# Last pass of two cross attentions: ten tiles summed on GpSimd instead of twelve, and the sums transposed ahead of the first output product

## The chip, the cores and the metric

The kernel runs on one core of a Trainium2 chip. The metric is the device time in microseconds (us) of that core for one execution. Five kinds of engine matter: TensorE (PE, with its weight loads shown apart as PEld), VectorE (DVE), ScalarE (ACT), GpSimd (POOL) and SyncE (SP), which issues the DMA loads.

## The reference, cut to what matters

A residual stream `x` of 128 tokens and width 512 goes through six stages. Each normalises `x` and adds its result back:

```
x = x + _L0_xattn_ref(_layernorm(x), ctx_4096, Wq, Wk, Wv, Wo)   # cross attention, 17 key tiles
x = x + _L0_attn_ref(_layernorm(x), ...)                         # latent attention
x = x + _L0_ffn_ref(_layernorm(x), ...)                          # experts
x = x + _L1_xattn_ref(_layernorm(x), ctx_4096, Wq, bq, Wkv, bkv, Wo, bo)   # cross attention, 16 key tiles
x = x + _L1_attn_ref(_layernorm(x), ...)                         # state space layer
x = x + _L1_ffn_ref(_layernorm(x), ...)
```

Both cross attentions have 32 heads of width 128 and 128 queries, and do

```
scores = jnp.einsum('bqhgd,bkhd->bhgqk', q, k) * scale
attn = softmax(scores)
out = jnp.einsum('bhgqk,bkhd->bqhgd', attn, v).reshape(b, q_len, 32 * 128)
return out @ Wo
```

In the first one the keys are 2048 context rows and the 128 latents (2176 rows, 17 tiles of 128), in the second the 2048 context rows (16 tiles).

## The kernel before, in words

A cross attention runs in eight passes, one for each group `g` of four heads. A tile of scores is 128 keys by 512 columns (four heads of 128 queries). For each tile of a pass:

- `SUB` (VectorE, L1044) subtracts the maximum, which stands in a PSUM bank, from the tile in SBUF.
- `EXP` (ScalarE, L909) takes the exponential in place.
- `PV` (TensorE, L812) multiplies it with the values and accumulates in a PSUM bank. The trace counts each float32 product as two matmuls.
- `SUM` (GpSimd, L1100 for the first tile of a pass, L1103 for the others) adds the tile to `total`, which stands in SBUF.

While a pass `g` does this, the scores of pass `g + 1` are computed; the last pass, `g = 7`, has no such work beside it, and its sums are split: GpSimd sums tiles 0 to `POOL_TILES - 1`, and VectorE the rest, into PSUM bank 0 (`ACC`, L1056). The first `ACC` adds two tiles that both stand in SBUF, each later one a tile in SBUF to the bank. `TOTAL` (L1061) adds GpSimd's `total` to the bank, and `ALL` (L1067) the last tile, and writes the sum to `top`.

The end of a cross attention is then this. `HOLD` (ScalarE, L930) copies the accumulated products to `heads`. `SUMT` (TensorE, L823) transposes the four 128 x 128 blocks of `top`, which waits for `ALL`. `INV` (VectorE, L1071 and L1074) sums over the keys and takes the reciprocal. `WO` j, j from 0 to 3 (TensorE, L834), multiplies the block of head j in `heads` with its part of the output weights, which waits for `HOLD`, and `XADD` j (VectorE, L1083) scales the result by the reciprocals and adds it to `x`. Each `XADD` waits for the one before it. `SUMT` and the four `WO` write to PSUM banks 5, 6 and 7 in turn, in the order in which they stand in the plan: the fourth and fifth of the five take the banks of the first and second again, and wait until VectorE has read these (`INV` reads the bank of `SUMT`, `XADD` j that of `WO` j).

What is behind the ends: after the first, TensorE goes on with L1185 and L1179 (products of the latent attention's weights, independent of `x`), while VectorE, GpSimd and VectorE again normalise `x` (L462 to L468), and TensorE transposes the result (L1251). The loads of `m_wo` (L1155) are released by the products of L1179. After the second end TensorE does eight matmuls on constants (L501) and the transposes of the normalised `x` (L506).

The order of the work is written out: `attention_plan` makes one list, and every engine walks it and takes its own entries in that order. Each engine runs its instructions in order, and a wait holds up all behind it on the same engine.

Of the kernel before, what the change touches and what calls it, by code (L numbers as in the profile page):

```python
# [80 lines left out]
SLOTS = 17  # L81
SCORE_BANKS = 2
OUT_BANKS, MAX_BANK, WORK_BANKS = (2, 3), 4, (5, 6, 7)
POOL_TILES = 12


def attention_plan(layer, tiles, per_kv, per_pair):
# [3 lines left out]
    def keys(c):  # L91
        return [("K", c)], [("KOUT", c)]

    def values(k, g):
        return [("V", k)], [("VOUT", k, g)]

    def both(pair):
        return pair[0] + pair[1]
# [4 lines left out]
    def boundary(g, h, leftover):  # L103

        more, old = h + 1 < GROUPS, g >= 0
        o = [("QA", h + 1)] if more else []
        o += ([("HOLD", g)] if old else []) + leftover
        o += [("SUMT", g), ("INV", g)] if old else []
        o += [("TURN", h), ("NEG", h)]
        o += [("QB", h + 1), ("QC", h + 1), ("QCOL", h + 1)] if more else []  # L110
        o += [("ROW", h)]
        o += [("QHI", h + 1)] if more else []
        o += [("SUB", h, 0)]
        o += [("WO", g, 0), ("WO", g, 1)] if old else []
        o += [("QLO", h + 1)] if more else []
        return o
# [8 lines left out]
    if layer == 0:  # L125
        plan = [("WK",), ("CTX", 0), ("WV",), ("K", 0), ("NORM",), ("KOUT", 0), ("CTX", 1), ("V", 0), ("XTURN",),
                ("XOUT",), ("VOUT", 0, -1), ("V", 1), ("TURNED",)]
# [8 lines left out]
    else:  # L136
        plan = [("WK",), ("WV",)] + both(keys(0)) + [("XTURN",), ("XOUT",)] + both(values(0, -1)) + [("TURNED",)]
# [7 lines left out]
    for g in range(GROUPS):  # L145
        h = g + 1
        ahead = h < GROUPS
        rounded = g in ROUNDED[layer]
        new_keys = ahead and h % per_kv == 0
        new_values = ahead and h % per_pair == 0  # L150
        next_values = list(range(value_steps)) if new_values else []
        delay = 3 if new_keys else 2
        for i in range(tiles + delay):
            k = i - delay
            scored = ahead and 0 <= k < tiles
            evictions = []
            if i == 8 and h + 1 < GROUPS and (h + 1) % per_pair == 0:
                plan += [("WV",)]
            if new_keys and i % 4 == 0 and i // 4 < chunks:
                fill, out = keys(i // 4)  # L160
                plan += fill
                evictions += out
            if next_values and (i in ROUNDED_VALUE_STEPS if rounded else i >= 3 and i % 2 == 1):
                fill, out = values(next_values.pop(0), g)
                plan += fill
                evictions += out
            if i == 14 and h + 1 < GROUPS and (h + 1) % per_kv == 0:
                plan += [("WK",)]
            if scored:
                plan += [("S", h, k)]  # L170
            if i < tiles:
                plan += [("EXP", g, i)]
            if rounded and 1 <= i <= tiles:
                plan += [("HI", g, i - 1)]
            if scored:
                plan += [("KEEP", h, k)]
            if i + 1 < tiles:
                plan += [("SUB", g, i + 1)]
            if (h in ROUNDED[1] if layer else g == 1) and i % 3 == 2 and i // 3 < chunks:
                plan += [("VHI", h, i // 3), ("VLO", h, i // 3)]  # L180
            if i == 1:
                plan += held_back
            if not ahead and POOL_TILES + 1 < i < tiles:
                plan += [("ACC", g, i - 1)]
            if not ahead and i == tiles:
                plan += [("TOTAL", g)]
            if scored:
                plan += [("MAX", h, k)]
            if 1 <= i <= tiles:
                plan += [("SUM", g, i - 1)] if ahead or i <= POOL_TILES else []  # L190
                plan += [("LO", g, i - 1)] if rounded else [("PV", g, i - 1)]
            if rounded and 3 <= i:
                plan += [("PV", g, i - 3)]
            if g and 1 <= i <= 4:
                plan += [("WO", g - 1, i - 1)] if i > 2 else []
                plan += [("XADD", g - 1, i - 1)]
            if i:
                plan += evictions
            else:
                held_back = evictions  # L200
        if ahead:
            plan += boundary(g, h, [e for k in next_values for e in both(values(k, g))])
        else:
            plan += [("HOLD", g), ("ALL", g), ("WO", g, 0), ("SUMT", g), ("INV", g), ("XADD", g, 0)]
            plan += [e for j in range(1, 4) for e in (("WO", g, j), ("XADD", g, j))]
    return plan

# [81 lines left out]
def build(nc, a, out):  # L289
# [15 lines left out]
    with ExitStack() as ctx:  # L305
        sems = {}

        def sem(name):

            name = SHARED.get(name, (name, 0))[0]  # L310
            if name not in sems:
                sems[name] = ctx.enter_context(nc.semaphore(name))
            return sems[name]
# [257 lines left out]
        def flat(ap):  # L571

            return ap.rearrange("p h n -> p (h n)")

        class Cross:
            def __init__(self, layer, before=None):
                self.layer = layer
                self.norm = (0, 3)[layer]
                self.tiles, self.per_kv, self.per_pair = ((17, 2, 4), (16, 1, 2))[layer]
                self.plan = attention_plan(layer, self.tiles, self.per_kv, self.per_pair)  # L580
                self.Wq, self.Wo = a[f"Wq{layer}"], a[f"Wo{layer}"]
                self.before = before.totals() if before else {}
                self.x_bank = {}
                items = sum(by * self.before.get(kind, 0) for kind, by in ITEMS.items())
                self.slot_before = [(items + RING - 1 - s) // RING for s in range(RING)]
# [350 lines left out]
            def dve(self, dve, early=None):  # L936
# [3 lines left out]
                def visit(e, t):  # L940
# [106 lines left out]
                    elif kind == "ACC":  # L1047
                        u = self.unit(e)
                        dve.wait_ge(self.sem("exps"), self.before.get("exps", 0) + u + 1)
                        if e[2] == POOL_TILES + 1:  # L1050
                            dve.wait_ge(self.sem("s_max"), t.at("s_max"))
# [95 lines left out]
        def mla_second_loads(sp):  # L1147

            sp.wait_ge(cross[0].sem("pv"), attended["pv"] - cross[0].tiles + 8)
            sp.wait_ge(cross[0].sem("sums"), attended["sums"] - POOL_TILES + 8)  # L1150
            sp.dma_start(flat(m_wqn[:]), a["m_wqn"]).then_inc(sem("m_wq_in"), 16)
# [1187 lines left out]
```

## Time and profile before

| | |
|---|---|
| time, median of 3 runs | 1178.96 us (1178.1 to 1180.19) |
| the profiled execution's own time | 1179.72 us |
| its span | 1177.9 us |
| TensorE busy | 1142.3 us, 97% of the span |
| VectorE busy | 748.1 us, 64% |
| ScalarE busy | 646.8 us, 55% |
| GpSimd busy | 551.0 us, 47% |
| mean granted TensorE clock | 0.991 of full |

The span is that of the instructions in the trace; the profiled execution's own time has 1.8 us around it. Busy shares are means over stages with different limits; the two ends of the cross attentions lie at about 378 to 397 us and 910 to 928 us from the span's start.

### The profile page before, as it was taken

To read this page: it belongs to the slowest core of one execution; us is meant where nothing else is said; L and a number is where in the kernel's file an instruction comes from. 1 tells how busy PE (TensorE), PEld (TensorE's weight loads), DVE (VectorE), ACT (ScalarE), POOL (GpSimd) and SP (SyncE) were. 2 spreads that over 40 slices of the span, in tenths; PEclk is the share of its full clock that TensorE was granted. 3 is DMA by queue.
4 is the path that set the end of the run, shared out by engine and by line. 5 is a ranking of instruction groups with operands and counts; after the bars stand their busy time and mean duration, and the time that the engine had idled before them with its cause. 6 is when DMAs were issued, how large, how long until landed. Compare 5 with 4: busy or idle time off the path is not lost.

```text
span 1177.9 us, 17410 instructions
## 1 busy us (share of the span) xinstructions
PE 1142.3 (97%) x5975; PEld 859.1 (73%) x5975; DVE 748.1 (64%) x1371; ACT 646.8 (55%) x1305; POOL 551.0 (47%) x453
## 2 busy tenths in 40 slices
PE   8999999999999898999999999999999989999998
PEld 6966768976664466796788689778965587877875
DVE  5376695457677583447645764575466587887784
ACT  5355564545555373236544645455444478887872
POOL 0054765745556200005673757367645445565561
PEclk9999999999999999999999999999999999999999
DMA  8012032022014763201202120212018297888820
GB/s 298 1 37 72 9 99 72 1 72 63 19 36 150 272 229 118 72 10 55 72 10 63 39 79 10 72 30 70 10 36 293 72 326 270 294 315 281 306 90 10
DMA packets 73328, 130.52 MB, mean 111 GB/s; under 512 B 6279, under 2 KB 17034, under 8 KB 72986
## 3 DMA queue, kind: packets, MB, share of 16 engines
q1 hardware_dynamic: 73242, 129.41, 32.7%
q8 instruction: 49, 0.80, 0.3%
q14 instruction: 37, 0.30, 0.1%
HBM read 129.07 MB, written 0.33 MB: 110 GB/s over the span
## 4 chain that ended last, share of the span: by engine, by line
PE 89%; DVE 5%; ACT 3%; issue 2%; DMA 1%; SPq 0%; POOL 0%; POOLq 0%; DVEq 0%; ACTq 0%
PE banks L812 14%; PE banks L516 14%; PE banks L517 14%; PE banks L518 14%; PE banks L1663 5%; PE banks L834 5%; PE banks L727 5%; PE banks L1720 4%; PE banks L1700 2%; PE banks L1685 1%; PE banks L1686 1%; PE banks L1690 1%; PE banks L1460 1%; PE banks L1477 1%; DVE s_conv L1989 1%
## 5 line engine op out<-in xcount | busy, mean ns | idle before, releaser
L1103 POOL TENSOR_TENSOR total<-total,scores 128x512 f32<-128x512 f32 x239 | 311.3, 1303 | 62.7 <-ACT scores L909 47.2
L1028 DVE TENSOR_TENSOR top<-top,banks 128x512 f32<-128x512 f32 x248 | 170.3, 687 | 212.9 <-ACT scores L904 210.2
L904 ACT ACTIVATE scores<-banks 128x512 f32<-128x512 f32 x264 | 157.2, 595 | 223.1 <-PE banks L518 216.2
L812 PE MATMUL banks<-scores,values 128*128 128x512 f32 x398 | 198.8, 593 | 2.5 <-ACT scores L909 2.5
L909 ACT ACTIVATE scores<-scores 128x512 f32<-128x512 f32 x264 | 165.2, 629 | 56.9 <-DVE scores L1044 54.0
L1044 DVE TENSOR_TENSOR scores<-scores,banks 128x512 f32<-128x512 f32 x264 | 176.2, 679 | 1.5 <-PE banks L786 1.5
L516 PE MATMUL banks<-q_hi,k_hi 128*128 128x512 f32 x264 | 156.9, 594 | 1.9 <-DVE q_lo L938 1.2
L1100 POOL COPY total<-scores 128x512 f32<-128x512 f32 x16 | 9.8, 612 | 236.4 <-ACT scores L909 236.4
L1948 POOL TENSOR_TENSOR gate_lo<-s_w,gate_hi 128x512 fp32r<-128x512 f32 x64 | 93.4, 1492 | 51.1 <-ACT gate_hi L1857 51.1
L516 PE MATMUL banks<-wv_hi,ctx_hi 128*128 128x256 f32 x392 | 112.6, 287 | 1.2 <-DVE wv_lo L938 1.2
L518 PE MATMUL banks<-wv_hi,ctx_lo 128*128 128x256 f32 x392 | 110.9, 283 | 0.0
L517 PE MATMUL banks<-wv_lo,ctx_hi 128*128 128x256 f32 x392 | 110.9, 283 | 0.0
L517 PE MATMUL banks<-q_lo,k_hi 128*128 128x512 f32 x264 | 104.1, 394 | 0.0
L812 PEld LDWEIGHTS banks<-scores,values 128*128 128x128 f32 x398 | 74.8, 189 | 39.3 <-issue 14.3
L518 PE MATMUL banks<-q_hi,k_lo 128*128 128x512 f32 x264 | 103.4, 392 | 0.0
L516 PE MATMUL banks<-ctx_hi,wk_hi 128*128 128x512 f32 (+1 forms) x208 | 93.5, 449 | 1.1 <-DVE ctx_lo L559 1.1
L516 PEld LDWEIGHTS banks<-q_hi,k_hi 128*128 128x128 f32 x264 | 49.9, 189 | 46.4 <-issue 30.7
L518 PE MATMUL banks<-ctx_hi,wk_lo 128*128 128x512 f32 (+1 forms) x208 | 79.6, 383 | 0.0
L517 PE MATMUL banks<-ctx_lo,wk_hi 128*128 128x512 f32 (+1 forms) x208 | 79.4, 382 | 0.0
L516 PEld LDWEIGHTS banks<-wv_hi,ctx_hi 128*128 128x128 f32 x392 | 74.9, 191 | 4.3 <-DVE wv_lo L938 1.6
L517 PEld LDWEIGHTS banks<-wv_lo,ctx_hi 128*128 128x128 f32 x392 | 75.0, 191 | 2.7 <-issue 1.0
L1663 PE MATMUL banks<-xlnT,s_w 128*128 128x128 f32 x640 | 75.8, 278 | 0.3 <-ACT xlnT L496 0.3
(302 smaller groups left out, 2185.4 us busy)
## 6 DMA issues: line engine op xcount, KB each, us to landing
s_w<-s_in SPq DMA_DIRECT2D x36, 1024.0 KB, 6.8
ring<-Wq SPq DMA_DIRECT2D x64, 256.0 KB, 4.3
ring<-Wo SPq DMA_DIRECT2D x64, 256.0 KB, 2.8
s_w<-s_out SPq DMA_DIRECT2D x16, 1024.0 KB, 5.7
m_wo<-m_wo SPq DMA_DIRECT2D x8, 1024.0 KB, 7.5
s_acum<-acum_rows SPq DMA_DIRECT2D x16, 512.0 KB, 6.6
e_w<-e_w SPq DMA_DIRECT2D x6, 1024.0 KB, 11.2
ring<-Wk SPq DMA_DIRECT2D x12, 256.0 KB, 3.9
```

The costliest lines, as they stand in the source:

```text
L516: pe.matmul(dst, w_hi, m_hi, start=start and n == 0, stop=False)
L517: pe.matmul(dst, w_hi, m_lo, start=False, stop=False)
L518: mm = pe.matmul(dst, w_lo, m_hi, start=False, stop=stop and n == len(pairs) - 1)
L727: mm = pe.matmul(dst[:, h * P:(h + 1) * P], w[c][:, h * P:(h + 1) * P], xlnT[:, c, :], start=(c == 0), stop=(c == 3))
L812: pe.matmul(banks[:, OUT_BANKS[g % 2], :], values[:, tile, kv * P:(kv + 1) * P], scores[:, u % SLOTS, :], start=(tile == 0), stop=(tile == ...
L904: nc.scalar.activation(scores[:, u % SLOTS, :], banks[:, u % SCORE_BANKS, :], ACT.Copy).then_inc(self.sem("s_kept"), 1)
L909: nc.scalar.activation(s, s, ACT.Exp).then_inc(self.sem("exps"), 1)
L1028: ins = nc.vector.tensor_tensor(top[:], top[:], s, ALU.max)
L1044: nc.vector.tensor_tensor(s, s, banks[:, MAX_BANK, :], ALU.add).then_inc(self.sem("subs"), 1)
L1103: ins = nc.gpsimd.tensor_tensor(total[:], total[:], s, ALU.add)
L1663: mm = pe.matmul(banks[:, conv_bank(m), t * P:(t + 1) * P], w[:, c, t * P:(t + 1) * P], xlnT[:, c, :], start=(c == 0), stop=(c == 3))
L1948: ins = nc.gpsimd.tensor_tensor(gate_lo[:, c, :], s_w[:, n % NSLOT, c, :], gate_hi[:, c, :].bitcast(F32), ALU.subtract)
```

## The change

Two edits, both of which act in the last pass of each cross attention alone. `POOL_TILES` goes from 12 to 10, so GpSimd does nine adds (after its first copy) in place of eleven, and VectorE's `ACC` begins two tiles earlier: five of them in place of three in the first cross attention, four in place of two in the second. The list at the end puts `SUMT` and `INV` ahead of `WO` 0.

```
-POOL_TILES = 12
+POOL_TILES = 10
...
-            plan += [("HOLD", g), ("ALL", g), ("WO", g, 0), ("SUMT", g), ("INV", g), ("XADD", g, 0)]
+            plan += [("HOLD", g), ("ALL", g), ("SUMT", g), ("INV", g), ("WO", g, 0), ("XADD", g, 0)]
             plan += [e for j in range(1, 4) for e in (("WO", g, j), ("XADD", g, j))]
```

VectorE, in the last pass of the first cross attention. L1044 is `SUB`, L1056 `ACC`, L1083 the addition to `x` of the pass before; lines with + are of the change, with - of before.

```order
 L1044 TENSOR_TENSOR scores<-scores,banks 128x512
 L1083 SCALAR_TENSOR_TENSOR x<-banks,stat,x 128x512
-L1044 TENSOR_TENSOR scores<-scores,banks 128x512 x10
+L1044 TENSOR_TENSOR scores<-scores,banks 128x512 x8
 L1056 TENSOR_TENSOR banks<-scores 128x512
+L1044 TENSOR_TENSOR scores<-scores,banks 128x512
+L1056 TENSOR_TENSOR banks<-scores,banks 128x512
+L1044 TENSOR_TENSOR scores<-scores,banks 128x512
+L1056 TENSOR_TENSOR banks<-scores,banks 128x512
 L1044 TENSOR_TENSOR scores<-scores,banks 128x512
 L1056 TENSOR_TENSOR banks<-scores,banks 128x512 x2
```

The add of two SBUF tiles now stands after eight subtractions in place of ten, and each of the last three subtractions has an add ahead of it. In the second cross attention the same two adds are put in; its list has one subtraction less behind them.

TensorE, at the end of the first cross attention. L812 is `PV`, L823 `SUMT`, L834 `WO`; each row is one instruction of the program.

```order
 L812 MATMUL banks<-scores,values 128x512 x13
-L834 MATMUL banks<-ring,heads 128x512
 L823 MATMUL banks<-const,top 128x128 x4
-L834 MATMUL banks<-ring,heads 128x512 x3
+L834 MATMUL banks<-ring,heads 128x512 x4
 L1185 MATMUL banks<-m_wkbd,m_wqn 128x64 x16
 L1179 MATMUL banks<-m_wo,m_wvc 32x512 x4
```

The four transposes have moved ahead of the first output product, so that all four products stand behind the wait for `ALL`. The second end reads the same.

The order of ScalarE and of the DMA queue does not change.

## Rows read from the trace of the kernel before

**Rows 1.** The page, part 4: shares of the chain of waits by engine.

```profile
PE 89%; DVE 5%; ACT 3%; issue 2%; DMA 1%; SPq 0%; POOL 0%; POOLq 0%; DVEq 0%; ACTq 0%
```

**Rows 2.** Chain of waits, first end: start (us), length (us), what.

```profile
390.04 1.10 PE banks L834 x2
391.13 0.45 PE banks L823 x4
...
392.56 0.40 issue
...
393.76 1.98 PE banks L834 x4
395.75 3.52 PE banks L1185 x32
...
401.98 7.47 DMA m_wo<-m_wo
```

**Rows 3.** Timeline, first end: start, length, instruction, idle before and its releaser.

```profile
378.20 6.06 DVE L1044 TENSOR_TENSOR scores<-scores,banks 128x512 f32<-128x512 f32 x10
...
379.60 9.71 PE L812 MATMUL banks<-scores,values 128*128 128x512 f32 x22 [0.38 <-ACT scores L909]
...
384.18 1.55 DVE L1056 TENSOR_TENSOR banks<-scores 128x512 f32<-128x512 f32 x1
...
385.64 0.67 DVE L1044 TENSOR_TENSOR scores<-scores,banks 128x512 f32<-128x512 f32 x1
...
386.24 1.49 DVE L1056 TENSOR_TENSOR banks<-scores,banks 128x512 f32<-128x512 f32 x2
386.35 0.63 ACT L909 ACTIVATE scores<-scores 128x512 f32<-128x512 f32 x1 [1.42 <-DVE scores L1044]
...
388.37 0.69 DVE L1061 TENSOR_TENSOR banks<-total,banks 128x512 f32<-128x512 f32 x1 [0.65 <-POOL total L1103]
389.10 0.69 DVE L1067 TENSOR_TENSOR top<-scores,banks 128x512 f32<-128x512 f32 x1
...
391.61 0.69 DVE L1071 TENSOR_REDUCE stat<-banks 128x4 f32<-128x512 f32 x1 [1.82 <-PE banks L823]
...
392.95 1.64 DVE L1083 SCALAR_TENSOR_TENSOR x<-banks,stat,x 128x512 f32<-128x512 f32 x2 [0.44 <-DVE stat L1074]
...
394.93 1.64 DVE L1083 SCALAR_TENSOR_TENSOR x<-banks,stat,x 128x512 f32<-128x512 f32 x2 [0.34 <-PE banks L834]
...
399.02 0.55 DVE L468 TENSOR_SCALAR rows<-x,ln 128x512 f32<-128x512 f32 x1
...
400.19 0.66 PE L1251 MATMUL banks<-const,rows 128*128 128x128 f32 x4
```

**Rows 4.** Timeline of GpSimd alone, first end, as rows 3.

```profile
382.48 2.69 POOL L1103 TENSOR_TENSOR total<-total,scores 128x512 f32<-128x512 f32 x2
...
383.90 1.27 POOL L1103 TENSOR_TENSOR total<-total,scores 128x512 f32<-128x512 f32 x1
```

**Rows 5.** Timelines, second end, as rows 3.

```profile
910.65 6.06 DVE L1044 TENSOR_TENSOR scores<-scores,banks 128x512 f32<-128x512 f32 x10
...
914.93 1.28 POOL L1103 TENSOR_TENSOR total<-total,scores 128x512 f32<-128x512 f32 x1
...
916.63 1.55 DVE L1056 TENSOR_TENSOR banks<-scores 128x512 f32<-128x512 f32 x1
...
920.81 0.70 DVE L1061 TENSOR_TENSOR banks<-total,banks 128x512 f32<-128x512 f32 x1 [1.83 <-POOL total L1103]
...
921.54 0.69 DVE L1067 TENSOR_TENSOR top<-scores,banks 128x512 f32<-128x512 f32 x1
...
923.20 0.69 DVE L1071 TENSOR_REDUCE stat<-banks 128x4 f32<-128x512 f32 x1 [0.98 <-PE banks L823]
...
924.20 1.63 DVE L1083 SCALAR_TENSOR_TENSOR x<-banks,stat,x 128x512 f32<-128x512 f32 x2
...
926.17 1.64 DVE L1083 SCALAR_TENSOR_TENSOR x<-banks,stat,x 128x512 f32<-128x512 f32 x2 [0.34 <-PE banks L834]
```

## The prediction, made before the changed kernel ran

> **What bounds the kernel now.** I read the chain of waits first: 89% of it is TensorE [rows 1], so in most of the span only less TensorE time would count. The change takes none away. It acts at two places where TensorE runs out of work, the ends of the cross attentions, so I read those in the chain and then in the timelines, engine by engine.
>
> First end. TensorE's last `PV` ends at 379.60 + 9.71 = 389.31 [rows 3]. It waits for `heads` and begins `WO` 0 at 390.04, then `SUMT` [rows 2]. VectorE's `INV` begins at 391.61, `XADD` 0 at 392.95, and `WO` 2, which needs the bank that `XADD` 0 reads, at 393.76, against 391.13 + 0.45 + 0.88 = 392.46 had it followed `WO` 1 at once (a product takes 1.98 - 1.10 = 0.88 of TensorE) [rows 2, 3]. `XADD` 3 ends at 394.93 + 1.64 = 396.57 [rows 3]. The reader is to see two lost stretches: `XADD` 0 waits for a chain that begins only behind `WO` 0, and TensorE stands still from about 392.5 to 393.76.
>
> Which of two paths goes on? The normalised `x` is ready at 399.02 + 0.55 = 399.57, and its transposes begin at 400.19 [rows 3]; TensorE comes without a pause from `WO` 2 through L1185 to them [rows 2]. So TensorE decides here, with 0.62 us of slack on VectorE's path.
>
> Second end. The sums are later: `TOTAL` waits 1.83 us for GpSimd, and `ALL` ends at 921.54 + 0.69 = 922.23 [rows 5]. `INV` begins at 923.20 and `XADD` 3 ends at 926.17 + 1.64 = 927.81 [rows 5]. Behind it TensorE does only products on constants until the normalised `x` comes, so VectorE's path decides.
>
> **The two adds moved to VectorE.** The VectorE subtractions follow each other at (6.06 - 0.67) / 9 = 0.60 us [rows 3]. In the change the first `ACC` stands behind eight of the ten. First end: the eighth starts at 378.20 + 7 x 0.60 = 382.39, and the `ACC` at 382.99. Its price is the one that isn't fixed. Before, it took 1.55 us [rows 3], and the later adds, with one operand in PSUM, took 0.70 and 0.79 together 1.49 [rows 3]. GpSimd's add from 383.90 ended at 385.17 [rows 4], and the `ACC` that had started at 384.18 ended at 385.73 [rows 3], 0.56 later: I read this as a wait for the running GpSimd add and then 0.56 of work. In the second end it fits too: GpSimd's add from 914.93 took 1.28, the next one follows some 1.42 later (382.48 to 383.90 [rows 4]), so it ends at 917.6, and the `ACC` ended at 918.18 [rows 5].
>
> The Trainium skill, "SBUF — State Buffer", section "Who interferes with whom", says that a VectorE instruction with two SBUF inputs and a GpSimd instruction that reads SBUF exclude each other, the later one blocking until the earlier is done, and that with one SBUF input there is no conflict. The trace agrees: 1.55 against 0.70 us [rows 3]. With the waiting, the sum below is 2.54 us; with a flat 1.55 per first add it would be 2.1.
>
> By the rows, then: at 382.99 GpSimd is in the add that began at 382.48 and ends at 383.75 [rows 4], so the `ACC` ends at 384.31. Subtraction 14 begins 0.09 before that (as 385.64 stands to 385.73), each add 0.60 behind its subtraction, each subtraction 0.61 behind an add: subtraction 16 begins at 386.64, a microsecond later than the 385.64 of before [rows 3]. The last two adds and `TOTAL` follow at 387.24, 388.03 and 388.8, and `ALL`, 0.73 behind `TOTAL`, ends at 390.2, which was 389.10 + 0.69 = 389.79 [rows 3]. So in the first end the adds make the sum 0.4 us later. TensorE doesn't feel the late subtraction: the last exponential (0.71 behind its subtraction, 0.63 long) is done at 387.98, and the last `PV` begins at 389.31 - 1.10 = 388.21. That cover is 0.23 us; beyond it each tenth delays the last `PV` by a tenth.
>
> In the second end the same steps begin at 910.65: eighth subtraction 914.84, first `ACC` 915.44, GpSimd's add ends at 916.21 [rows 5], the `ACC` at 916.77, subtraction 15 (the last) at 917.89, then adds at 918.49 and 919.28, `TOTAL` at 920.04 without a wait, since GpSimd's tenth tile, begun at 916.35 and held up by at most the 0.56, is done by 918.2, and `ALL` ends at 921.46, 0.77 earlier than before.
>
> On GpSimd the two adds removed are 2 x 1.27 us and more [rows 4]. They are worth nothing in themselves beyond the wait of `TOTAL`; what GpSimd does next for the latent attention (the clearing and spreading of a weight) only starts earlier.
>
> **`SUMT` first.** Now `SUMT` starts when `ALL` has landed (0.05 us, from the gaps of 0.04 between dependent instructions, as 388.37 + 0.69 to 389.10 [rows 3]), and all four `WO` are queued behind it. Four transposes alone take 0.66 to their result (L1251) [rows 3] and 0.45 of TensorE [rows 2].
>
> First end: `SUMT` 390.25 to 390.91, `INV` at 390.93, `XADD` 0 1.00 later as in the second end [rows 5], at 391.93. `WO` 0 runs from 390.70, its result is there at 391.80, in time. Four `XADD` in a row take 3.4 us (two pairs of 1.64 [rows 3] and a gap): the last ends at 395.3, not 396.57. The banks turn with the order: `WO` 2 takes the bank of `SUMT`, which `INV` has read by 391.6, and `WO` 3 that of `WO` 0, which `XADD` 0 has read by 392.7. TensorE needs them at 392.46 and 393.34, so it no longer stops: 390.70 + 2 x 0.88 + 1.98 = 394.44, and L1185 follows, not at 395.75. That is **1.31 us** off TensorE, and since VectorE's path gains 1.25 and had 0.62 of slack, TensorE's 1.31 is what the first end gives. In the first end `XADD` 0 also had a pause of 0.40 us that waited for nothing [rows 2]; whether it comes back changes only the path with slack.
>
> Second end: `SUMT` from 921.51, `INV` at 922.19, `XADD` 0 at 923.19, the last `XADD` ends at 926.6, not 927.81: **1.23 us**. `WO` 0 began at 923.20 - 0.02 - 0.45 - 1.10 = 921.63 before [rows 2, 5]; `heads` is no limit for its 921.96 now.
>
> Sum: 2.54 us. The profiled execution took 1179.72, so 1177.2 by it; the median shown is 0.76 lower, so 1176.4 against 1178.96.
>
> **Bounds of the unknown price.** If each first `ACC` meets a GpSimd add that has just begun, it takes 1.27 + 0.56 = 1.83 and `ALL` is 0.5 later at both ends; with the 0.40 pause in the second end as well, the ends give 0.81 and 0.33, together 1.1: 1177.8. If `ALL` is early enough not to count, `WO` 0 starts with `heads` (390.04 and 921.63), and the ends give 395.75 - 393.78 = 1.97 and, with the last `XADD` ending at 922.75 + 3.4 = 926.15, 1.66: 1175.3. I take the middle, since it follows from where GpSimd's adds stood.
>
> **Rivals.** (a) *The sums come late* and the ends give 1.1 to 2: 1177.0 to 1177.8. For it: all four products now stand behind `ALL`, so what `ALL` loses TensorE loses; against it, only the first `ACC` is uncertain.
>
> (b) *The first end is hidden.* The chain goes through a load of `m_wo` of 7.47 us from 401.98 [rows 2]. If that landing kept its time, only the second end would count: 1177.7. Against it: the load is released by the products of L1179, which stand on TensorE behind the transposes and move with them.
>
> (c) *Slower.* VectorE's adds to the bank could cost as much as the first `ACC`, 1.55 and not 0.70, for GpSimd is working beside them. Four of them in the first end and three in the second, 0.85 each, put 6.0 us on `ALL` against the 2.54 gained: 1182.4. It decides from 0.36 us more per add. Against it: before, two such adds took 1.49 [rows 3] while GpSimd was still adding, as the 0.65 wait of `TOTAL` shows [rows 3].
>
> (d) *More*: the upper bound, 1175.3.
>
> **How the numbers follow.** The forecast (1175.9 to 1176.9) has 0.60, (a) 0.18, (b) 0.10, (c) 0.05, (d) 0.07. This kernel's measurement tells about 0.2%, 2.4 us, from no change, and the forecast lies just beyond that, so I count three quarters of it, 0.45, as faster, with (d) 0.52. Same: the rest of the forecast, (a) and (b), 0.43. Slower: (c). The range from 1175.3 to 1178.0 takes in all but (c) and some measurement scatter.
>
> **What would show it.** Right: five and four `ACC` rows, the first of each about 1.3 us, the others 0.7; `ALL` ending 12.0 and 10.8 us after the first of these subtractions began (11.6 both times before); no idle time of `TOTAL` on GpSimd; `SUMT` the first thing on TensorE after the last `PV`; no wait of `WO` 2 or 3 for an `XADD`; L1185 beginning about 5.1 us after the last `PV`, not 6.4. Wrong: a bank add of over 1 us; TensorE waiting for an exponential before the last `PV`; the same distance from the last `XADD` to the landing of `m_wo` no longer holding.

## The result, and the profile after

The changed kernel took 1174.11 us (median of 7 runs, 1170.1 to 1176.3), the kernel before 1178.96 us (7 runs, 1176.76 to 1181.22): ratio 0.9955, 95% interval 0.9936 to 0.9975. That is faster, but 4.85 us and not 2.5, and below the range.

The profiled execution of the changed kernel took 1170.1 us, 9.6 less than that of before. This can't all be the two ends, so I measure each end from its own start, the first subtraction of VectorE's last long row. First end, timeline of the changed kernel, columns as in rows 3:

```profile
375.58 4.86 DVE L1044 TENSOR_TENSOR scores<-scores,banks 128x512 f32<-128x512 f32 x8
...
380.36 1.60 DVE L1056 TENSOR_TENSOR banks<-scores 128x512 f32<-128x512 f32 x1
...
384.86 1.48 DVE L1056 TENSOR_TENSOR banks<-scores,banks 128x512 f32<-128x512 f32 x2
...
386.38 0.69 DVE L1061 TENSOR_TENSOR banks<-total,banks 128x512 f32<-128x512 f32 x1
...
387.11 0.69 DVE L1067 TENSOR_TENSOR top<-scores,banks 128x512 f32<-128x512 f32 x1
387.94 0.63 PE L823 MATMUL banks<-const,top 128*128 128x128 f32 x4 [1.16 <-DVE top L1067]
388.41 3.60 PE L834 MATMUL banks<-ring,heads 128*128 128x512 f32 x8
388.61 0.69 DVE L1071 TENSOR_REDUCE stat<-banks 128x4 f32<-128x512 f32 x1 [0.81 <-PE banks L823]
...
389.60 3.40 DVE L1083 SCALAR_TENSOR_TENSOR x<-banks,stat,x 128x512 f32<-128x512 f32 x4
...
396.45 0.66 PE L1251 MATMUL banks<-const,rows 128*128 128x128 f32 x4
```

`ALL` ends 12.22 us after that start (11.59 before [rows 3]), and still `XADD` 3 ends at 17.42, against 18.37, and the transposes of the normalised `x` begin at 20.87, against 21.99: **1.12 us** gained. The four products run as one piece (x8, 3.60) and the four `XADD` as one (3.40): no product waits for a bank any more. Chain of waits of the same stretch, where TensorE goes from the transposes to L1185 without the pauses of [rows 2]:

```profile
387.94 0.63 PE banks L823 x4
388.57 3.43 PE banks L834 x8
392.01 3.52 PE banks L1185 x32
```

Second end, timeline of the changed kernel:

```profile
905.54 4.86 DVE L1044 TENSOR_TENSOR scores<-scores,banks 128x512 f32<-128x512 f32 x8
...
910.32 1.60 DVE L1056 TENSOR_TENSOR banks<-scores 128x512 f32<-128x512 f32 x1
...
915.15 0.69 DVE L1061 TENSOR_TENSOR banks<-total,banks 128x512 f32<-128x512 f32 x1
...
915.88 0.69 DVE L1067 TENSOR_TENSOR top<-scores,banks 128x512 f32<-128x512 f32 x1
916.71 0.63 PE L823 MATMUL banks<-const,top 128*128 128x128 f32 x4 [0.93 <-DVE top L1067]
...
918.37 3.40 DVE L1083 SCALAR_TENSOR_TENSOR x<-banks,stat,x 128x512 f32<-128x512 f32 x4
```

The last `XADD` ends at 918.37 + 3.40 - 905.54 = 16.23, against 17.16 before [rows 5]: **0.93 us**. `TOTAL` no longer waits for GpSimd.

So these two traces show 2.05 us at the ends. Most of the other 7.5 us between the two profiled executions is TensorE's clock: (1 - mean clock) x span is 10.6 us before and 1.2 after. Stretches of the kernel before (from and to, length, TensorE busy with number of instructions, granted clock, DMA share, GB/s), each half-clock stretch behind the one that led to it:

```profile
364.00:368.80 4.80, 2.95 (x18) 1.00 0.46 160
368.80:372.20 3.40, 3.40 (x7) 0.50 0.84 258
444.00:447.30 3.30, 1.23 (x13) 1.00 0.00 0
447.30:450.70 3.40, 2.92 (x15) 0.50 0.02 5
897.80:901.30 3.50, 1.65 (x14) 0.99 1.04 386
901.30:904.70 3.40, 3.40 (x6) 0.50 1.04 387
956.00:959.30 3.30, 1.25 (x11) 1.00 1.02 356
959.30:962.70 3.40, 3.40 (x18) 0.50 1.05 348
970.90:972.90 2.00, 0.12 (x2) 1.00 1.04 387
972.90:976.40 3.50, 3.48 (x11) 0.51 0.86 319
1168.00:1170.90 2.90, 2.54 (x14) 1.00 0.00 0
1170.90:1174.30 3.40, 3.40 (x16) 0.50 0.00 0
```

Six times the clock falls to its lower level (0.50, that is 1.2 of 2.4 GHz); each stretch loses 1.7 us of full clock. Five times this comes behind a place where TensorE had little to do, a thin place. Ahead of the sixth, in the last stage, TensorE was busy for 2.54 of 2.90 us, so the busy time doesn't show why the clock fell there. None of the six is at an end. In the changed kernel's execution the first five places stand at full clock, and the last falls there too:

```profile
363.00:368.00 5.00, 3.15 (x18) 1.00 0.44 157
441.00:447.00 6.00, 3.50 (x18) 1.00 0.01 3
894.00:900.00 6.00, 4.15 (x20) 1.00 1.04 387
949.80:956.00 6.20, 4.01 (x36) 1.00 1.00 328
963.00:969.00 6.00, 4.10 (x24) 1.00 1.04 390
1162.20:1165.60 3.40, 2.99 (x15) 0.50 0.04 12
```

### The profile page after: what moved, and what is told of

It is laid out like the page before. It is cut to its first block, busy times and chain, and to the rows that moved or that the text cites. A ratio compares the mean times of both kernels' runs of the same rounds, so it can differ in the third digit from the quotient of the medians.

```text
span 1168.3 us, 17410 instructions
## 1 busy us (share of the span) xinstructions
PE 1133.2 (97%) x5975; PEld 853.9 (73%) x5975; DVE 752.9 (64%) x1375; ACT 646.5 (55%) x1305; POOL 544.8 (47%) x449
## 4 chain that ended last, share of the span: by engine, by line
PE 87%; DVE 7%; ACT 3%; issue 2%; DMA 0%; SPq 0%; POOL 0%; POOLq 0%; DVEq 0%; ACTq 0%
PE banks L516 14%; PE banks L517 14%; PE banks L518 14%; PE banks L812 12%; PE banks L1663 5%; PE banks L727 5%; PE banks L834 4%; PE banks L1720 4%; PE banks L1700 2%; DVE scores L1044 1%; PE banks L1686 1%; PE banks L1685 1%; PE banks L1690 1%; PE banks L1460 1%; PE banks L1477 1%
## 5 line engine op out<-in xcount | busy, mean ns | idle before, releaser
L1103 POOL TENSOR_TENSOR total<-total,scores 128x512 f32<-128x512 f32 x235 | 305.1, 1299 | 59.6 <-ACT scores L909 44.7
L812 PE MATMUL banks<-scores,values 128*128 128x512 f32 x398 | 198.8, 594 | 2.6 <-ACT scores L909 2.6
L1044 DVE TENSOR_TENSOR scores<-scores,banks 128x512 f32<-128x512 f32 x264 | 176.3, 679 | 1.5 <-PE banks L786 1.5
L812 PEld LDWEIGHTS banks<-scores,values 128*128 128x128 f32 x398 | 74.1, 188 | 38.6 <-ACT scores L909 13.5
```

Of the source, the lines that this page charges most:

```text
L812: pe.matmul(banks[:, OUT_BANKS[g % 2], :], values[:, tile, kv * P:(kv + 1) * P], scores[:, u % SLOTS, :], start=(tile == 0), stop=(tile == ...
L1044: nc.vector.tensor_tensor(s, s, banks[:, MAX_BANK, :], ALU.add).then_inc(self.sem("subs"), 1)
L1103: ins = nc.gpsimd.tensor_tensor(total[:], total[:], s, ALU.add)
```

## The experiments

The mean granted clock of each of the following runs is on record, so "clock lost" below is (1 - clock) x span, as a mean over runs. "At like clocks" is the difference from the kernel before that is left when each run's time is corrected for its clock lost: a least-squares fit to the 220 runs of the four sets that follow, with one slope (0.82 us of time per us of clock lost), one base for each set and one difference for each kernel; intervals are 95%.

**One edit alone, and both kernels again.** `tiles_only`: `POOL_TILES = 10` in the old order. `turn_only`: the new order with 12.

> The kernel before, unchanged, as a control that lists the granted clock of each run. Theory A (the ends give about 2.0 us, 1.12 and 0.92 as the two traces show from the same point, and the other 2.8 us of the measured 4.85 are full-speed TensorE time that fell to half clock in the runs of before by chance): ratio 1.000 within 0.002, and its runs scatter in steps of some 1.7 us, the mean clock going from 0.999 to 0.991 with them, some as good as 1172. Theory B (the change itself keeps the clock from falling): ratio 1.000, and all its runs stand at a lower clock (0.990 to 0.993) than all runs of the changed kernel.

> The changed kernel, unchanged. Theory A: about 2.0 us faster where clocks are alike, so a ratio of about 0.998, anywhere from 0.995 to 1.000 by the clocks of its runs. Theory B: 0.9955 again, with a mean clock at least 0.002 above the control's.

> POOL_TILES = 10 alone, the first output product still ahead of the transposes. By the traces the transposes begin 12.77 us after the subtractions' row in the first end and can't be sooner than 11.86 in the second (11.92 before), since TensorE is at the first product until then; so the adds moved are worth 0 and 0.06 us: theory A 0.0 to 0.1 us, ratio 1.000 at like clocks. Theory B, if the adds keep the clock up: 2 to 3 us faster.

> The transposes first, with POOL_TILES = 12. ALL ends 11.59 and 11.58 us after the row of subtractions, as before, against 12.22 and 11.03 of the whole change; the ends then give 1.12 + 0.63 = 1.75 and 0.92 - 0.55 = 0.37, together 2.1 us, as much as the whole change. Theory A: ratio 0.998 at like clocks, 1.75 and 0.37 in its trace. Theory B, if the order keeps the clock up: 0.9955, with a clock 0.002 above the control's.

| | median us (runs) | ratio to before, interval | clock lost us | at like clocks us |
|---|---|---|---|---|
| `before_again` | 1177.14 (12) | 0.9993, 0.9979 to 1.0006 | 6.4 | 0 |
| `after_again` | 1172.83 (6) | 0.9959, 0.9945 to 0.9973 | 4.9 | -2.6 +- 0.4 |
| `tiles_only` | 1175.93 (12) | 0.9986, 0.9971 to 1.0 | 6.6 | -0.7 +- 0.5 |
| `turn_only` | 1175.37 (12) | 0.9981, 0.9964 to 0.9997 | 6.0 | -1.5 +- 0.5 |

The kernel before runs from 1173.55 to 1180.57 with nothing changed, and its clock goes with it (0.997 to 0.991). Theory A's first half holds: 2.6 of the 4.85 us is there at like clocks. Theory B is out in the form written for these runs, since the clocks of the two kernels overlap (0.991 to 0.997 and 0.994 to 0.997). The edits together give about what they give apart. `tiles_only` was expected to give 0.0 to 0.1 us; its ends give 0.25 and 0.01 in its trace. `turn_only` fell short of the 2.1 us expected for it: its ends give 1.21 and -0.17, and VectorE's timeline of its second end shows why:

```profile
912.11 0.70 DVE L1056 TENSOR_TENSOR banks<-scores 128x512 f32<-128x512 f32 x1
...
916.85 0.70 DVE L1061 TENSOR_TENSOR banks<-total,banks 128x512 f32<-128x512 f32 x1 [3.23 <-POOL total L1103]
917.58 0.69 DVE L1067 TENSOR_TENSOR top<-scores,banks 128x512 f32<-128x512 f32 x1
```

The first `ACC` took only 0.70, but the GpSimd add beside it, begun at 912.12, took 1.81 and not 1.28, so GpSimd was done later, and `ALL` ended 12.1 us after the start, not 11.58. Twelve tiles on GpSimd leave `SUMT` waiting for it, and ten don't: that is what the first edit is for.

**The thin places filled.** Products on constants (results unused) where TensorE stood idle ahead of the half-clock stretches, in both kernels; the last pass's `TURN` as an example. Five more places are alike, and at three of them a wait changes its place as well:

```
+                        if e[1] == GROUPS - 1:
+                            keep_busy(pe, self.work_bank(t), 1)
                         pe.wait_ge(self.sem("s_max"), t.at("s_max"))
...
```

> The kernel before with products on constants (results unused) put into the places where TensorE stood idle ahead of a half-clock stretch: before TURN and ROW of the last pass of both cross attentions (1.3 us), at the end of the latent attention (0.9 and 1.7 us), at the start of the state space layer (1.7 us twice) and in the last stage (0.4 us). Theory A (the half-clock stretches come from these places, which the change doesn't touch): clock 0.997 to 1.000 in all runs, little scatter, about 1171.5, so some 6 us faster than before (ratio 0.995). Theory B (the change's own ends keep the clock up): the clock stays at 0.990 to 0.997 and nothing is gained.

> The changed kernel with the same fillers. Theory A: 2.0 to 2.6 us faster than the kernel before with fillers, as the ends give in the traces at like places, about 1169: ratio to before 0.9925 to 0.993. Theory B: 4 to 5 us faster than the kernel before with fillers.

Both have a clock of 1.000 in nearly all runs: `warm_before` 1170.05 us (12 runs, ratio to before 0.995, 0.9934 to 0.9965), `warm_after` 1167.92 us (6 runs, 0.9931, 0.9907 to 0.9954), **2.1 us** apart, 2.5 in the fit. The ends in their two traces are 1.12 and 1.29 us apart. Three of the filled places in the trace of `warm_before`, as stretches, busy and at full clock:

```profile
364.00:370.00 6.00, 5.54 (x24) 1.00 0.63 204
440.00:450.00 10.00, 9.31 (x41) 1.00 0.13 37
946.00:956.00 10.00, 9.27 (x69) 1.00 0.95 323
```

That settles the split: with the clock out of the way the change is worth about what its ends show, and filling places that the change doesn't touch takes some 6 us off the kernel before (0.5%).

**Eleven tiles.** `turn_eleven` is the change with `POOL_TILES = 11`; `warm_eleven` the same with the fillers.

> The changed kernel with POOL_TILES = 11, no fillers. If ALL alone decides when the transposes start, one add and one wait less on VectorE put ALL 1.5 us earlier (10.7 and 9.6 us after the row of subtractions), so that HOLD decides (WO 0 at 11.8 and 10.95): both ends 0.75 us shorter than with 10, 1.5 us in all, 3.5 to 4 us under before at like clocks. Rival: GpSimd's eleventh tile comes late, or VectorE's first add slips in between two GpSimd adds and GpSimd loses 0.55 us; TOTAL waits for GpSimd, and the gain over 10 tiles is under 0.5 us.

> POOL_TILES = 11, the transposes first, and the fillers. If both theories of the two runs beside it hold, the fastest: 1.5 us under the changed kernel with fillers, about 1167.5, ratio to before 0.991.

`turn_eleven`: 1171.35 us (12 runs, 0.9958, 0.9942 to 0.9974), -4.0 +- 0.5 at like clocks, against -2.6 with ten. VectorE's timeline of its second end:

```profile
909.48 1.01 DVE L1056 TENSOR_TENSOR banks<-scores 128x512 f32<-128x512 f32 x1
...
913.12 0.70 DVE L1061 TENSOR_TENSOR banks<-total,banks 128x512 f32<-128x512 f32 x1 [0.64 <-POOL total L1103]
913.85 0.69 DVE L1067 TENSOR_TENSOR top<-scores,banks 128x512 f32<-128x512 f32 x1
```

`ALL` ends 10.44 us after the start, later than the 9.6 expected, since `TOTAL` waits 0.64 for GpSimd again, but that is enough: the next transposes come 0.58 us sooner than with ten tiles, and 0.92 in the first end, 1.5 together as expected. `warm_eleven` is the fastest of all kernels run: 1167.34 us (6 runs, 0.9926, 0.9904 to 0.9948); its 0.6 us under `warm_after` is within the scatter of six runs each.

**Why the changed kernel loses less clock.** Over all its listed runs it lost 5.1 us (24 runs, standard error 0.4), before 7.1 (108 runs, 0.24), and the 2 us between are worth 0.82 x 2 = 1.7 us of time. So of the 4.85 us, 2.6 are the ends and about 1.7 a smaller loss of clock; the rest is within the scatter of two medians of seven runs. The thin places are the same ones in both kernels. The last set moves them against each other:

> The changed kernel once more, beside the two that follow. So far its 13 runs lost 5.05 us of full-speed clock ((1 - clock) x span, mean) against 7.06 in 65 runs of before, though the five thin places of TensorE's work are the same in both. Theory A (chance): 6 to 7 us lost in this set, median about 1174. Theory C (the change set the thin places closer to a spacing at which fewer of them fall, since a place that falls makes all later ones some 1.5 us late): 4.5 to 5.5 us lost again, median about 1173.

> The changed kernel with products on constants ahead of SUMT (2.14 us at each end, of which 1.16 and 0.93 fall into its wait), so that all behind the ends comes 0.98 and 1.21 us later, about the spacing of the kernel before, without any idle time put back. At like clocks 2.2 us slower than the changed kernel in all theories. Theory A: clock lost as in the changed kernel of the same job. Theory C: lost as in before, about 7.0 us (an estimate from the lengths and distances of the thin places in the traces: 2.3 of the 5 fall, against 1.35), so 1177, no faster than before.

> The same with 3.86 us of products at each end: all behind comes 2.70 and 2.93 us later, 5.6 us slower than the changed kernel at like clocks. Theory A: clock lost as in delay_near, and the time 3.4 us above it. Theory C: at this spacing only about 1.05 of the 5 places fall (the same estimate), 4.8 us lost, so only some 1.6 us above delay_near: 1178.6.

> The kernel before with three products on constants (2.57 us) ahead of the last pass's WO 0 at both ends, 0.73 of it in the wait for heads: all behind the ends comes 1.84 us later, 3.7 us slower than before at like clocks, no idle time of the ends added or taken but that wait. Its thin places then stand at about the spacing of delay_far. Theory C (the spacing decides how many places fall): lost clock down from the 7.0 us of before to about 4.9, so only some 1.9 us slower than before. Theory A (chance) or B (the order of the change's ends decides): 7.0 us lost as in before, and the full 3.7 us slower.

```
                         if g < GROUPS - 1:
                             ...
                         else:
+                            keep_busy(pe, self.work_bank(t), 2)          # delay_far: 4
+                            keep_busy(pe, self.work_bank(t), 1, 256)
                             pe.wait_ge(self.sem("e_sum"), t.at("e_sum"))
...
+                        if j == 0 and e[1] == GROUPS - 1:                # before_far
+                            keep_busy(pe, self.work_bank(t), 3)
                         pe.wait_ge(self.sem("held"), t.at("held"))
```

| | median us (runs) | ratio to before, interval | clock lost us | at like clocks us |
|---|---|---|---|---|
| `after_third` | 1171.83 (11) | 0.9964, 0.9951 to 0.9977 | 5.1 | as above |
| `delay_near` | 1176.39 (12) | 0.9999, 0.998 to 1.0018 | 7.35 +- 1.9 | -0.2 +- 0.5 |
| `delay_far` | 1177.18 (12) | 1.0013, 0.9997 to 1.0028 | 5.3 +- 1.3 | +2.9 +- 0.5 |
| `before_far` | 1178.46 (11) | 1.0009, 0.9996 to 1.0021 | 5.8 +- 0.8 (before beside it 8.0) | +2.6 +- 0.6 |

At like clocks the delays cost what was put in for the first two (2.2 and 5.6 us on -2.6 give -0.4 and 3.0), and less than the 3.7 expected for `before_far`, whose trace shows 1.60 at the first end and 1.23 to 1.60 at the second (against the two traces of before), not 1.84 each. `delay_near` has the change's order, and its ends, as stretches of its trace, hold no idle time at all:

```profile
384.00:392.00 8.00, 8.00 (x24) 1.00 0.82 316
913.00:922.00 9.00, 9.00 (x26) 1.00 0.02 7
```

Yet it loses as much clock as the kernel before; so ends without idle time don't by themselves keep the clock up. `delay_far` and `before_far`, both later, lose less again. All three go the way of theory C (7.0, 4.8 and 4.9 us expected), each difference being some two to three times its standard error. Supported, then, and not closed: the spacing of the thin places decides how many of them fall.

## Why the prediction was wrong

Its steps at the ends held, but for one. `SUMT` is first on TensorE behind the last `PV`, no product waits for a bank, TensorE decides in the first end and VectorE's path in the second, and bank adds stayed at 0.7. So rivals (b) and (c) are out. For (b), L1216 stands behind the landing of `m_wo`. Its rows in the chain of waits, the first from the kernel before, the second from the changed one:

```profile
411.90 1.16 PE banks L1216 x8
...
407.96 1.16 PE banks L1216 x8
```

Counted from the row of subtractions it begins at 33.70 us before and at 32.38 after, so the load hid nothing of the first end's gain.

One of the signs of being wrong did come: TensorE waits for an exponential ahead of the last `PV`. The first `ACC` ended 0.27 us later than forecast, more than the cover of 0.23, and the row of `PV` is 0.10 longer than in [rows 3]. Timeline of the changed kernel, first end:

```profile
376.97 9.81 PE L812 MATMUL banks<-scores,values 128*128 128x512 f32 x22 [0.39 <-ACT scores L909]
...
385.65 0.30 PEld L812 LDWEIGHTS banks<-scores,values 128*128 128x128 f32 x2 [0.66 <-ACT scores L909]
```

It cost nothing, since `SUMT` then waits 1.16 us for `ALL` anyway.

Two terms were somewhat large for the first trace. The sum was 1.31 + 1.23 = 2.54 us; that trace shows 1.12 + 0.93, the filled kernels 2.1, the fit 2.6 +- 0.4. First, the `ACC` of two SBUF tiles took 1.60 and not 1.33. The rule was right: GpSimd's add in the way ended at 380.13 + 1.28 = 381.41, and the `ACC` 0.55 later, at 381.96. But in this execution GpSimd's adds stood 0.27 us later against VectorE's row than in [rows 4]. Timeline of GpSimd in the changed kernel, first end:

```profile
380.13 1.28 POOL L1103 TENSOR_TENSOR total<-total,scores 128x512 f32<-128x512 f32 x1
...
381.55 1.53 POOL L1103 TENSOR_TENSOR total<-total,scores 128x512 f32<-128x512 f32 x1
```

Second, `SUMT` began 0.14 us behind `ALL`, not 0.05.

Another execution of the same kernel, the trace of `after_third`, meets the forecast. Timeline of VectorE, first end:

```profile
382.21 1.32 DVE L1056 TENSOR_TENSOR banks<-scores 128x512 f32<-128x512 f32 x1
```

The first `ACC` takes 1.32 in the second end too, `ALL` ends 11.94 and 10.75 us after the start, and the ends are 1.41 and 1.21 shorter than in the first trace of before. The sum of the ends was about right, then, and the price of the `ACC` changes from one execution to the next.

The step that failed is the one from the sum of the ends to the time: "The profiled execution took 1179.72, so 1177.2 by it; the median shown is 0.76 lower, so 1176.4". The range under "How the numbers follow" comes from the unknown prices at the ends too, with 0.2 us at its upper end for scatter. Both took the time outside the ends as fixed. The runs showed that it isn't: the kernel before moves by 7 us with its half-clock stretches (1173.55 to 1180.57), and the changed kernel lost 2 us less clock on average, worth 1.7 us. That it did so because the shorter ends moved the thin places against each other is supported and not shown. The profile had it: the profiled execution's mean clock of 0.991 is 0.009 x 1177.9 = 10.6 us of full clock lost, four times the gain I was adding up, and I read no row of it. A term "0 to 10 us of lost clock, may change" belonged in the range, and the share of TensorE in the chain was the reason why it counts.

## What to carry to other kernels

A stall at the head of an in-order queue is worth removing where the next engine's work can fill it, and the split of a sum between two engines should be set so that the sum is ready just when the queue comes free: here eleven tiles, not ten or twelve. Before a small change is costed, look at the granted clock by stretch: where it falls behind thin places of TensorE, filling those with idle products was worth some 6 us here, over twice what the ends of the change give. And compare two traces from a common start near the edit, and runs at like clocks, never end to end.

## What the runs showed of the hardware

The same place falls in one execution and not in another of the same kernel: the end of the latent attention stood at 0.50 from 447.3 to 450.7 in the first trace of before (above) and at 1.00 in the second:

```profile
446.80:450.20 3.40, 2.67 (x16) 1.00 0.03 5
```

Of the eleven traces of kernels without added products at the thin places, ten have the last stage at half clock; of the other five places, none to five stand at half clock. The Trainium skill, "TensorE: Matmul & The Clock Gate", section "What's actually happening", says that the gate isn't in step with the kernel's start, so that the slow matmuls of one kernel differ from run to run; the traces agree.

The add of two SBUF tiles is a race. In the second trace of before, second end, it began 0.01 us ahead of GpSimd's add instead of behind one (timelines of VectorE and GpSimd):

```profile
913.74 0.70 DVE L1056 TENSOR_TENSOR banks<-scores 128x512 f32<-128x512 f32 x1
...
913.75 1.81 POOL L1103 TENSOR_TENSOR total<-total,scores 128x512 f32<-128x512 f32 x1
```

VectorE then takes 0.70 and GpSimd 1.81, 0.54 more than its 1.27, and `ALL` ends 0.54 later than in [rows 5] (12.12 us after the start against 11.58). The Trainium skill, "SBUF — State Buffer", section "Who interferes with whom", says that the order of issue decides which of the two blocks; both orders stand here, with 1.01 to 1.60 against 0.70 on VectorE.
